# Attention with experts: scores interleaved with the states' products in eight tiles, block products in four, and a step that works on seven chunks

**Profiler page.** One profiled execution on the slowest core, in us unless ns is written; L12 is line 12 of the kernel. 1 busy time (PEld: TensorE's weight loads), 2 busy tenths in 40 slices (PEclk: granted clock), 3 DMA queues, 4 the chain that ended last, 5 costly groups with the idle time before them and its releaser, 6 DMA issues.

```text
span 341.6 us, 11558 instructions
## 1 busy us (share of the span) xinstructions
PE 325.6 (95%) x4232; PEld 207.2 (61%) x4232; DVE 285.0 (83%) x799; ACT 166.2 (49%) x676; POOL 230.2 (67%) x373
## 2 busy tenths in 40 slices
PE   6999999999999999999999999999999999999994
PEld 3445465666666666656666666656666565675663
DVE  1769998898888988798897988889888898979873
ACT  2344545454554544455455455445545545454540
POOL 2456787587666877668766776768776687767652
PEclk9999999999999999999999999999999999999999
DMA  7600000000000000000000000000000000000000
GB/s 203 167 2 4 10 8 11 2 11 11 10 10 8 0 8 8 8 8 8 8 0 8 8 8 8 8 0 8 8 8 8 8 8 8 0 9 12 8 10 17
DMA packets 11443, 5.52 MB, mean 16 GB/s; under 512 B 1440, under 2 KB 11424, under 8 KB 11424
## 3 DMA queue, kind: packets, MB, share of 16 engines
q1 hardware_dynamic: 10592, 5.06, 5.6%
q10 hardware_dynamic: 832, 0.20, 0.3%
HBM read 3.16 MB, written 2.10 MB: 15 GB/s over the span
## 4 chain that ended last, share of the span: by engine, by line
PE 79%; ACT 10%; DVE 5%; POOL 3%; issue 2%; POOLq 0%; DVEq 0%
PE bank L369 13%; PE bank L411 10%; PE bank L425 10%; PE bank L383 9%; PE bank L289 7%; ACT q2Th L583 7%; PE bank L290 6%; PE bank L293 6%; PE bank L345 6%; DVE f L835 4%; PE bank L284 3%; PE bank L260 3%; PE bank L334 2%; PE bank L305 2%; ACT k2T L581 2%
## 5 line engine op out<-in xcount | busy, mean ns | idle before, releaser
L383 PEld LDWEIGHTS bank<-kv,s2m 64*64 64x64 f32 x2048 | 64.7, 134 | 16.2 <-issue 12.5
L383 PE MATMUL bank<-kv,s2m 64*64 64x64 f32 x2048 | 73.5, 221 | 0.0
L645 POOL TENSOR_TENSOR kv<-rot,vl 128x1024 f32<-128x1024 f32 x32 | 62.4, 1951 | 2.5
L835 DVE TENSOR_REDUCE f<-wF 128x128 f32<-128x1024 f32 x32 | 61.7, 1927 | 1.2 <-ACT wF L546 1.2
L771 DVE TENSOR_TENSOR trig<-bank,cst 128x512 f32<-128x512 f32 x64 | 41.2, 685 | 17.6 <-ACT vl L569 13.6
L369 PE MATMUL bank<-q2Th,k2T 32*64 32x256 f32 x512 | 52.2, 398 | 3.6 <-ACT q2Th L583 0.3
L855 DVE TENSOR_TENSOR s2m<-bank,cst 128x512 f32<-128x512 f32 x64 | 41.2, 685 | 16.8 <-PE bank L369 16.8
L868 DVE TENSOR_TENSOR qZ<-bank,rot 128x512 f32<-128x512 f32 x64 | 44.3, 693 | 7.6 <-PE bank L411 7.4
L637 POOL TENSOR_TENSOR rot<-trig 128x128 f32<-128x128 f32 x64 | 29.0, 453 | 27.6 <-DVE trig L771 27.6
L560 ACT ACTIVATE dS<-bank,cst 128x128 f32<-128x128 f32 (+1 forms) x128 | 34.8, 355 | 23.2 <-PE bank L345 23.2
L700 POOL TENSOR_TENSOR rstd<-vare,cst 128x1 f32<-128x1 f32 x32 | 20.7, 648 | 37.5 <-DVE vare L750 37.5
(11 more groups left out here) (77 smaller groups left out, 554.8 us busy)
## 6 DMA issues: line engine op xcount, KB each, us to landing
x_sb<-in_L_attn_x SPq DMA_DIRECT2D x8, 256.0 KB, 5.1
out<-res SPq DMA_DIRECT2D x32, 64.0 KB, 1.5
w_e<-in_L_ffn_We SPq DMA_DIRECT2D x1, 512.0 KB, 4.7
cst<-shape_consts SPq DMA_DIRECT2D x1, 134.5 KB, 2.4
w_raw<-in_L_attn_Wq SPq DMA_DIRECT2D x2, 64.0 KB, 3.1
w_raw<-in_L_attn_Wk ACTq DMA_DIRECT2D x1, 64.0 KB, 2.6
w_raw<-in_L_attn_Wv ACTq DMA_DIRECT2D x1, 64.0 KB, 3.1
w_raw<-in_L_attn_Wout ACTq DMA_DIRECT2D x2, 32.0 KB, 3.2
```

Source lines behind the costliest of these rows:

```text
L383: mm = pe.matmul(p_z[half][rows, slot * ZF:(slot + 1) * ZF], s2m[p][rows, half * HB + slot, :], kv[p][rows, h * ZF:(h + 1) * ZF], start=(s ...
L645: nc.gpsimd.tensor_tensor(kv[p][:, :].rearrange("p (h d i) -> p h d i", h=H, d=D), k1.unsqueeze(2).to_broadcast([P, H, D, D]), v.unsqueeze ...
L835: nc.vector.tensor_reduce(f[c % 2][:, :], wF[:, :, :].rearrange("p e m -> p m e"), AX.X, ALU.add).then_inc(f_ready, 1)
```

**Starting point.**

| | before |
|---|---|
| median of three runs | 343.85 us (343.73 to 343.97) |
| profiled execution | 343.49 us, span 341.6 us |
| TensorE matmul, busy | 325.6 us, 95% |
| TensorE weight load, busy | 207.2 us, 61% |
| VectorE, busy | 285.0 us, 83% |
| GpSimd, busy | 230.2 us, 67% |
| ScalarE, busy | 166.2 us, 49% |
| chain that ended last | PE 79%, ACT 10%, DVE 5%, POOL 3% |

**Computes.**

```python
xn = layernorm(x)                                   # x: 8 x 512 x 128, float32
q1, k1, q2, k2, v = (xn @ W.T as 16 heads of 8 for each W);  q1, k1, q2, k2 = rotary(...)
pattern = where(causal, (q1 k1^T / 8) * (q2 k2^T / 8), 0)
s = (pattern @ v) @ Wout.T
gate = softmax(xn @ Wg); the two largest of 8 experts, weights scaled to sum 1
e = sum over the two of weight * (xn @ We[expert])
out = x + s * silu(e)
```

**Change tried.** All five engines get a new order of work. A step now touches chunks from three ahead to three behind, with buffers of four where two were, and 20 steps of 38 lie in the loop (before, 24 of 32). On TensorE the scores of one chunk alternate with the states' products of the chunk before it, on row groups that the other does not use; the block part alternates its two halves, and the second half writes the other 64 rows of its bank, so q1 is projected with those rows swapped in 64 of its columns, has a swapped table, and y is swapped back as it is copied. Values, y and the output share bank 1, the two expert halves share bank 2. ScalarE weighs all eight experts (before, four of them were VectorE's), storing them so that the experts of a column are neighbours; the gate's last product goes from GpSimd (two operations) to VectorE (one). In the diff, the `step` that begins with `from_block` is TensorE's and the one that begins with `copy_y` ScalarE's; `run(op, at, c, k)` does op for chunk c + k if there is such a chunk.

```diff
-        p_qk = p_tt = bank[0]
-        p_vl = bank[1]
+        p_qk = bank[0]
         p_ds = bank01[:, :, 0:GH * ZF]
-        p_f = [bank[2], bank[3]]
-        p_y = bank[6]
-        p_out = bank[3]
+        p_vl = p_y = p_out = bank[1]
+        p_f = bank[2]
+        p_tt = bank[3]
...
+                for u in range(NSUB):
+                    rows, other = slice(u * SUB, (u + 1) * SUB), slice((1 - u) * SUB, (2 - u) * SUB)
+                    pe.matmul(p_qk[rows, 0:SUB], xnT[c % 4][:, other], w_qk[:, 0:SUB], start=True, stop=True,
+                              skip_group_check=True)
+                times_weights(at, c, p_qk[:, SUB:4 * C], 0, slice(SUB, 4 * C), w_qk[:, SUB:4 * C],
+                              waits).then_inc(qk_mm, 1)
...
+            def score(at, c, gi, half, u):
+                p = c % 2
+                rows = slice(32 * (half * 2 + gi), 32 * (half * 2 + gi) + 32)
+                cols = slice(u * SUB, (u + 1) * SUB)
+                mm = pe.matmul(p_s2[half][cols, gi * GH * SUB:(gi + 1) * GH * SUB], k2T[p][rows, cols],
+                               q2Th[p][rows, :, cols], start=True, stop=True, skip_group_check=True)
...
+            def from_state(at, c, gi, half, u):
+                if c == 0 and u == 0:
+                    return
+                rows = slice(32 * (half * 2 + gi), 32 * (half * 2 + gi) + 32)
+                cols = slice(u * SUB, (u + 1) * SUB)
+                S = S_lo[c][:, :] if u == 0 else dS[c][:, 0, :] if c == 0 else S_mid[c][:, :]
+                to = slice((u ^ half) * SUB, ((u ^ half) + 1) * SUB)
+                mm = pe.matmul(p_z[half][to, gi * GH * ZF:(gi + 1) * GH * ZF], q2T[c % 4][rows, cols], S[rows, :],
+                               start=(gi == 1), stop=True, skip_group_check=True)
...
+            def scores_and_states(at, c, gi):
+                old, co = after(at, -1), (c - 1) % NCH
...
+                for u in range(NSUB):
+                    for half in range(2):
+                        if exists(at):
+                            score(at, c, gi, half, u)
+                        if exists(old):
+                            from_state(old, co, 1 - gi, half, u)
...
+            def from_block(at, c):
                 for slot in range(HB):
                     for half in range(2):
+                        h = half * HB + slot
+                        for u in range(NSUB):
+                            rows = slice(u * SUB, (u + 1) * SUB)
+                            to = slice((u ^ half) * SUB, ((u ^ half) + 1) * SUB)
+                            mm = pe.matmul(p_z[half][to, slot * ZF:(slot + 1) * ZF], s2m[c % 2][rows, h, :],
+                                           kv[c % 4][rows, h * ZF:(h + 1) * ZF],
+                                           start=(slot == 0 and c == 0 and u == 0), stop=False, skip_group_check=True)
...
+            def sum_y(at, c):
                 for half in range(2):
                     pe.wait_ge(qZ_ready[half], at(1))
+                if is_peeled(at, 0, 1):
+                    pe.wait_ge(dS_ready, at(2))
+                else:
+                    pe.wait_ge(gated_ready, at(0))
...
+            def step(at, c):
+                run(from_block, at, c, -1)
+                run(experts_1, at, c, 0)
+                run(project_out, at, c, -2)
+                run(transposes, at, c, 1)
+                run(project, at, c, 2)
+                run(sum_y, at, c, -1)
+                run(experts_0, at, c, 1)
+                if exists(after(at, 1)) or exists(after(at, 0)):
+                    scores_and_states(after(at, 1), (c + 1) % NCH, 0)
+                run(values, at, c, 2)
+                run(transpose_x, at, c, 3)
+                run(wait_for_block, at, c, 0)
+                run(wait_for_increments, at, c, 1)
+                if exists(after(at, 1)) or exists(after(at, 0)):
+                    scores_and_states(after(at, 1), (c + 1) % NCH, 1)
+                run(increments, at, c, 1)
...
+            def step(at, c):
+                run(copy_y, at, c, -2)
+                run(half_tanh, at, c, -1)
+                run(values, at, c, 1)
+                run(copy_xT, at, c, 2)
+                run(weigh_0, at, c, 0)
+                run(mask_state, at, c, 0)
+                run_split(copy_hi, at, c, 2)
...
+                run(gates, at, c, 1)
+                run(weigh_1, at, c, 0)
+                run(front, at, c, 1)
...
+                for e in range(half * EB, (half + 1) * EB):
+                    mul = nc.scalar.activation(wF[c % 2][:, :, e], p_f[:, (e - half * EB) * C:(e - half * EB + 1) * C],
+                                               ACT.Copy, scale=wgt[c % 2][:, e:e + 1])
...
+                nc.scalar.mul(yT[c % 2][0:SUB, :], p_y[0:SUB, 0:P], 0.5 / (D * D))
+                for u in range(NSUB):
+                    cp = nc.scalar.mul(yT[c % 2][SUB:P, u * SUB:(u + 1) * SUB],
+                                       p_y[SUB:P, (1 - u) * SUB:(2 - u) * SUB], 0.5 / (D * D))
...
+                times_trig(c, slice(0, SUB), C_TRIG_SWAP)
+                times_trig(c, slice(SUB, 2 * C), C_TRIG).then_inc(trig_ready[0], 1)
...
+                nc.vector.tensor_reduce(f[c % 2][:, :], wF[c % 2][:, :, :], AX.X, ALU.add).then_inc(f_ready, 1)
...
+                nc.vector.scalar_tensor_tensor(g[c % 2][:, :], tanh_f[c % 2][:, :], 1.0, f[c % 2][:, :], ALU.add,
+                                               ALU.mult).then_inc(g_ready, 1)
```

More of the change, by code:

```diff
@@ L21 @@
 NCH = T // P
+AHEAD = 3
+BEHIND = 3
+LOOP = (8, 28)
 EPS = 1e-5
@@ L63, in two, with four @@
             return [sb(f"{name}{i}", shape, dt) for i in range(2)]
+        def four(name, shape, dt=F32):
+            return [sb(f"{name}{i}", shape, dt) for i in range(4)]
         def sem(name):
@@ L79, in attention_moe_kernel @@
         x_sb = sb("x_sb", [P, N, C])
[L80 to L83, removed]
+        stats = two("stats", [P, 6])
+        mean_var = four("mean_var", [P, 2])
+        vare = two("vare", [P, 1])
+        rstd = two("rstd", [P, 1])
         xn = two("xn", [P, C])
-        xnT = two("xnT", [P, P])
+        xnT = four("xnT", [P, P])
         high_bits = sb("high_bits", [P, 1], U32)
-        xnT_bits = sb("xnT_bits", [P, P], U32)
-        xnT_hi = two("xnT_hi", [P, P], F32R)
-        xnT_lo = two("xnT_lo", [P, P], F32R)
+        xnT_bits = two("xnT_bits", [P, P], U32)
+        xnT_hi = four("xnT_hi", [P, P], F32R)
+        xnT_lo = four("xnT_lo", [P, P], F32R)
         w_bits = sb("w_bits", [P, NW, BANK], U32)
@@ L106, in attention_moe_kernel @@
         qZ = two("qZ", [P, H * ZF])
-        yT = sb("yT", [P, P])
-        wF = sb("wF", [P, E, C])
+        yT = two("yT", [P, P])
+        wF = two("wF", [P, C, E])
         f = two("f", [P, C])
         tanh_f = two("tanh_f", [P, C])
-        f_tanh = sb("f_tanh", [P, C])
         g = two("g", [P, C])
@@ L114, in attention_moe_kernel @@
         res = two("res", [P, C])
[L116 to L127, removed]
+        top = two("top", [P, 8])
+        idx = two("idx", [P, 8], U32)
+        logit_less_top = two("logit_less_top", [P, E])
+        exp_logit = two("exp_logit", [P, E])
+        exp_sum = two("exp_sum", [P, 1])
+        chosen_first = two("chosen_first", [P, E])
+        chosen = two("chosen", [P, E])
+        exp_chosen = two("exp_chosen", [P, E])
+        exp_chosen_sum = two("exp_chosen_sum", [P, 1])
+        denom = two("denom", [P, 1])
+        inv_denom = two("inv_denom", [P, 1])
+        wgt = two("wgt", [P, E])
         bank01 = ctx.enter_context(nc.psum_tensor("bank01", [P, 2, BANK], F32))
@@ L177, in steps, with peeled, value, after @@
         def steps(eng, step):
-            for i in range(NCH):
-                step(lambda k, s=1, i=i: s * i + k, i % NCH, first=i == 0, last=False)
-            with eng.Fori(1, B - 1) as b:
+            def peeled(s):
+                step(lambda k, m=1: m * s + k, s % NCH)
+            for s in range(-AHEAD, LOOP[0]):
+                peeled(s)
+            with eng.Fori(LOOP[0] // NCH, LOOP[1] // NCH) as b:
                 held = {}
[L188 to L191, removed]
+                def value(m, k):
+                    if (m, k) not in held:
+                        held[m, k] = eng.snap(b * (m * NCH) + k)
+                    return held[m, k]
                 for i in range(NCH):
-                    step(lambda k, s=1, i=i: value(s, s * i + k), i % NCH, first=False, last=False)
-            for i in range(N - NCH, N):
-                step(lambda k, s=1, i=i: s * i + k, i % NCH, first=False, last=i == N - 1)
+                    step(lambda k, m=1, i=i: value(m, m * i + k), i)
+            for s in range(LOOP[1], N + BEHIND):
+                peeled(s)
+        def after(at, d):
+            return lambda k, m=1: at(k + m * d, m)
         def is_peeled(at, low, high):
@@ L202, in exists, with run, run_split @@
         def exists(at):
-            return not is_peeled(at, N, N + NCH)
```

(206 more changed lines are left out.)

493 lines of the change are left out of this document (155 added, 338 removed).

**Predicted.** TensorE was taken to bound the kernel: its 8.2 us plus 0.3 us of waits made 8.5 us a step, 47 us less over 32 steps, with 3 us given back for fill and drain: 300 us, range 284 to 322.

**After the run.** Slower: a run takes 8.3% more time than it did.

The changed kernel takes 371.70 us (369.91 to 375.36, four runs) against 343.79 us before: a ratio of 1.0827, 95% interval 1.0732 to 1.0922. The profiled execution took 370.07 us, with a span of 368.3 us.

The account below looks back on a forecast made before the run.

Parts of the forecast that it names:

- a step of 8.5 us: Whole loop step: TensorE's 8.2 us plus 0.3 us of waits, in place of 9.98 us.
- 8.2 us of TensorE's work: TensorE's step: 9.98 us, less 1.4 for packing and 0.5 for the block part, plus 0.15 for the split projection.
- 0.3 us of waits: Added to TensorE's 8.2 us a step because three engines come near each other: TensorE 8.2, VectorE 7.9, ScalarE near 7.
- packing shortens its step: TensorE's scores and states' products: sixteen at once over eight tiles, twice, in place of 2.83 us, saving 1.4 us a step.
- the estimate of 0.7: TensorE's scores and states' products: 0.7 us for each of two groups of sixteen over eight tiles.
- Four tiles gain only 0.5 us in the block part: TensorE's block part, 2.16 us a step on two tiles: four would halve it if tiles were the limit; 0.5 counted.
- VectorE falls to 7.9 us a step: VectorE's step: 8.70 us, less 0.68 (weighing) and 0.57 (sum over experts), plus 0.4 (gate's product, split table product).
- estimate 1.36 us: VectorE's sum over experts, 1.93 us with strided reads: 1.36 us for 1024 elements when reading neighbours.
- a ring through the bank that values, y, output and increments share: Shared bank's members queue behind other engine work: step 10.6 us, kernel 367 us; chance of slower 0.05.
- its 4.7 and 5.9 us: Shared bank's ring: its members alone about 4.7 us, plus some 5.9 us queued behind their engines' other work.

**Why the prediction was wrong.**

The forecast was 300 us, by a step of 8.5 us in place of 9.98; the kernel got slower, 371.70 us, with a step of 10.87 us in the loop. The main cause is two faults of the new order, each of which hides what mending the other gains. VectorE's product of 8 elements for the chosen experts was put where GpSimd's 1.95 us outer product runs and is held until that ends: 1063 ns on average in place of 167. And TensorE waits ahead of its second score group (42.6 us in 31 waits) for a table product that VectorE makes only after a copy of values multiplied just before; behind many of these gaps, though not all, its clock is granted at 1.2 GHz. With the small product moved alone the kernel took 351.81 us, with the gap filled alone (by zeros) 354.80, with both 325.68, and with an existing expert product moved into the gap in place of the zeros 321.42 us, 6.7% faster than the kernel before. The steps show each fault by itself: 9.2 us with the small product moved and the clock full, 10.7 us with it moved and the clock down in part of the step, 10.3 us with the clock full and the collision left in.

In the forecast's own terms the step was 8.2 us of TensorE's work and 0.3 us of waits. Measured were 7.8 us of work at the full clock, 0.9 us more for the clock (8.7 us busy), and 2.1 us idle.

- **TensorE bounds the kernel, and packing shortens its step** (forecast: 8.2 us of work). Right as to the work. With both faults mended TensorE has 161.72 us of work in 190 us, 7.8 us a step, just below VectorE's 8.0. Sixteen scores and states' products over eight tiles take some 0.6 us at the full clock (212.56 to 213.17 us on the chain of the changed kernel), against the estimate of 0.7.
- **Four tiles gain only 0.5 us in the block part, since 34 ns a matmul may be the pace of issue.** Too low: 64 matmul records take 1.09 us at the full clock, where 32 had taken 1.08. That saves 1.07 us. In the changed kernel the gain was often invisible, because that very stretch ran at the half clock: 1.91 us in the step from 200 us.
- **VectorE falls to 7.9 us a step.** The sum was right for its own work: the sum over experts fell to 1207 ns (estimate 1.36 us), and with the collision mostly moved away VectorE has 166.57 us in 190 us, 8.0 us a step. What failed is that each operation was priced as if it ran alone. In the changed kernel VectorE has 155.10 us in 190 us, 8.9 us a step, and 1.06 us of it is the small product, 0.9 us more than it takes when GpSimd does not hold it. The Trainium skill, page "SBUF — State Buffer", section "Who interferes with whom", says that a VectorE instruction with two SBUF inputs contends with a GpSimd instruction that reads SBUF. The trace agrees: both inputs of the small product lie in SBUF, and it ended 0.03 us after the outer product did.
- **0.3 us of waits are enough for three engines this near to each other.** This is the step that failed most: TensorE idles 2.1 us a step, and still 1.35 us with both faults mended. The new order has TensorE multiply the values, and then wait until ScalarE has copied them and VectorE, behind that copy, has made a table product, before the second scores of the same step; the trace shows 1.6 us a step of that wait with the small product moved (49.8 us in 31 waits).
- **The clock was not in the sum at all.** It was taken from the loop before, where it was 1.00. In the changed kernel it is 0.89 in the loop. Where it falls, increments, block part and the first expert product take 3.61 us behind the gap and 2.11 us at the full clock, 1.5 us more in such a step; over the loop that comes to 0.9 us a step.
- **The way to a slower kernel, a ring through the bank that values, y, output and increments share, at 10.6 us a step and 367 us.** Near the measured time by luck, and no row gives its 4.7 and 5.9 us: with all four still in that bank, and only the small product and one expert half moved, the step is 9.15 us. One leg of that ring is in the gap all the same, since TensorE waits there for the two banks that the increments write.

What stays open: why 321.42 us is still 21 us above the forecast. The step is 9.15 us in place of 8.5, which over 32 steps is those 21 us, and its idle time is 1.35 us in place of 0.3. ScalarE's weighing costs 490 ns an operation with its spread-out stores, where 374 ns was its price before; its share of that idle time was not tried, nor was making the table product ahead of the wait for the values' copy.

**What to carry to other kernels.**

When work is reordered across engines, look at which pairs of VectorE and GpSimd operations will then run at the same time: a small VectorE operation with two SBUF inputs, placed beside a long GpSimd one, costs the rest of the long one (here 0.9 us a step). Look as well for a place where TensorE waits for a round trip through other engines, ask whether the work behind that wait needs it at all, and put existing work into the gap: 0.69 us of expert products moved into it, with the collision all but gone, took 30.4 us off the time (351.81 to 321.42), more than 32 times their own length (22 us). They gained by the clock: steps at the full clock took 9.2 us without them and 9.15 us with them. And undo two suspects together as well as one by one: each alone left the kernel 2 to 5% slower than before, both made it 5 to 7% faster.

**What the runs showed of the hardware.**

- TensorE's clock falls in the middle of a loop. In the changed kernel TensorE was nearly idle from 202.8 to 204.7 us, and its clock was granted at half from 205.5 to 208.8 us: the cost falls on work that comes after the gap. Not every such gap brings it down: with the small product moved, three steps in a row had the same wait of 1.7 us, and the clock was 0.84, 1.00 and 0.84. 1.6 us a step of multiplied zeros made the kernel 16.9 us faster, and held the clock at 1.00 throughout the loop.
- Interleaved over four 64x64 tiles, matmul records of 64 columns go at 17 ns each (64 in 1.09 us), where two tiles gave 34 ns; a float32 matmul is two records. The Trainium skill, page "TensorEngine Tiling (Array Packing)", section "Instruction Overhead", gives each matmul about 60 cycles of overhead, by which I estimate 25 ns at 2.4 GHz. Taken over all four tiles the trace has less, and decides; each tile by itself has 16 records in 1.09 us, 68 ns each, which does not contradict the figure.
- Small VectorE operations with one tensor input were held as well: the experts' weights (128x8, one tensor and one scalar per row) took a median of 422 ns, and 231 ns in the kernel before. In the changed kernel one ended at 203.15 us and GpSimd's rotation beside it at 203.12, and 30 of 32 ended so, within 0.06 us of a rotation.
